# Graph network on one core: in the first graph convolution the dense pass runs four half steps behind the edges

## The edit

All node parts move four half steps (two pair steps) later (`NLAG`), with loops that are two steps longer; GpSimd's shift of the node tiles goes with them. The turning back of the scanned sums (`src_rows` on TensorE, `src_result` on ScalarE) moves from the second to the first half of the same pair step, and SyncE stores them one pair step earlier. ScalarE's and VectorE's opening calls for tile 0 are dropped, since the loop now reaches them.

```diff
+NLAG = 4
@@ tile_at
-            q, h = (half - by) // 2, (half - by) % 2
+            q, h = (half - by - NLAG) // 2, (half - by - NLAG) % 2
@@ SyncE, gcn1
-                        m, i, _ = back(n, j, rounds, 3)
+                        m, i, _ = back(n, j, rounds, 2)
                         if half and not outside(m, NQ):
                             sp.wait_ge(s_mt, m + 1)
...
-                pairs(sp, step, 3, late=1)
+                pairs(sp, step, 2 + NLAG // 2, late=1)
@@ GpSimd, gcn1
+            def shift_nodes(n, j):
+                for half in range(2):
+                    t, u = tile_at(n, j, half, 0)
+                    if not outside(t, ND):
+                        pool.wait_ge(s_nl[u], 16 * (t // 8 + 1))
+                        pool.tensor_tensor(X1[u][:, :, :], X1[u][:, :, :], bnrow[:, 1:2, :].to_broadcast([P, R, C]), ALU.add).then_inc(s_n1, 1)
+
             for n in range(NQ):
...
-                for half in range(2):
-                    t, u = tile_at(n, j, half, 0)
-                    pool.wait_ge(s_nl[u], 16 * (t // 8 + 1))
-                    pool.tensor_tensor(X1[u][:, :, :], X1[u][:, :, :], bnrow[:, 1:2, :].to_broadcast([P, R, C]), ALU.add).then_inc(s_n1, 1)
+                shift_nodes(n, j)
...
+            for n in range(NQ, NQ + NLAG // 2):
+                shift_nodes(n, n % 4)
@@ ScalarE, gcn1
-                    if half:
+                    if not half:
                         src(src_result, 2)
-                    else:
                         src(src_square, 0)
...
-            node_square(0, 0)
-            pairs(act, gcn1, 2)
+            pairs(act, gcn1, 1 + NLAG // 2)
@@ VectorE, gcn1
-            node_centre(0, 0)
-            pairs(dve, gcn1, 3)
+            pairs(dve, gcn1, 2 + NLAG // 2)
@@ TensorE, gcn1
-                    if half:
+                    if not half:
                         src(src_rows, 2)
...
-            pairs(pe, gcn1, 2)
+            pairs(pe, gcn1, 2 + NLAG // 2)
```

## The program it belongs to

```python
def gcn_conv(x, src, dst, deg_inv_sqrt, W, b):
    h = x @ W
    norm = deg_inv_sqrt[src] * deg_inv_sqrt[dst]
    out = segment_sum(h[src] * norm[:, None], dst, num_segments=N)
    return out + b
...
    src = concatenate([edge_index[0], arange(N)])      # self loops
    dst = concatenate([edge_index[1], arange(N)])
    ...
    h = relu(gcn_conv(x, src, dst, dis, W1, b1))       # 64 -> 128
    out = relu(gcn_conv(h, src, dst, dis, W2, b2))     # 128 -> 64
...
    h = maximum(_layernorm(x), 0.0)
    x = x + _L1_gnn_ref(h, edge_index, W1, b1, W2, b2)
```

## Where the time went without the edit

| what | value |
|---|---|
| profiled execution, its time | 3473.94 us |
| its span | 3471.9 us |
| `gcn1`: gathers of the first pair issued | 1607.7 to 1617.4 us |
| start of the first scaling of source rows, pairs 0, 1, 2 | 1623.06, 1639.29, 1656.07 us |
| 1900 to 2100 us: busy PE / VectorE / ScalarE / GpSimd | 131.3 / 178.5 / 106.0 / 151.1 us |
| there, VectorE's idle time before the nodes' reduction L1275, all of it but 0.1 for the square L749 | 12.8 us, 25 reductions |
| gather L569 GF<-e,eidx: mean, and idle before 784 of them | 0.983 us, 226.8 us "issue" |
| shift of a tile by GpSimd, L625 | 1.31 us mean, 1.28 alone |

### Its profile

The page is one execution under the profiler, slowest core; times in us unless marked ns, Lnnn a source line. Parts: engine busy times, 40 slices in busy tenths (PEclk is TensorE's granted clock), DMA queues, the critical chain, the costliest instruction groups (busy, mean ns, idle before and its releaser), DMA issues.

```text
span 3471.9 us, 49266 instructions
## 1 busy us (share of the span) xinstructions
PE 2204.6 (63%) x9074; PEld 1031.4 (30%) x9074; DVE 2705.5 (78%) x6191; ACT 1299.9 (37%) x2406; POOL 2554.2 (74%) x2508
## 2 busy tenths in 40 slices
PE   5981113656665566664666666665778778878776
PEld 1220012222222333332222322222444444444433
DVE  6998778877776777776898888897877777777775
ACT  0003443433332333332455555554433333333333
POOL 4777777777775777776877777774677777777776
PEclk9995555766665666666787777888766665666666
DMA  1116883544443545543555555555322222222221
GB/s 41 26 25 200 294 278 103 138 127 125 125 124 88 81 77 78 81 77 83 114 135 129 131 131 131 128 130 127 65 61 60 62 59 59 60 59 59 57 56 20
DMA packets 359958, 347.58 MB, mean 100 GB/s; under 512 B 163898, under 2 KB 246125, under 8 KB 359880
## 3 DMA queue, kind: packets, MB, share of 16 engines
q1 hardware_dynamic: 284614, 272.64, 25.0%
q0 software_dynamic: 75264, 74.16, 17.6%
q10 hardware_dynamic: 2, 0.00, 0.0%
HBM read 194.66 MB, written 155.75 MB: 101 GB/s over the span
## 4 chain that ended last, share of the span: by engine, by line
POOL 28%; issue 19%; DVE 10%; PE 8%; ACT 2%; DMA 1%; DVEq 1%; ACTq 0%; POOLq 0%; SPq 0%
POOL GF L569 20%; POOL out L643 8%; PE bank L1578 3%; PE bank L1570 2%; DVE HN L1283 2%; DVE xcn L1295 1%; DVE X1S L1225 1%; DVE X1S L1228 1%; ACT sqn L749 1%; ACT HTN L764 1%; DMA GF<-ag,eidx 1%; PE bank L1619 1%; DVE OB L1290 1%; DVE lnn L1275 1%; DVE lns L1241 1%
## 5 line engine op out<-in xcount | busy, mean ns | idle before, releaser
L569 POOL DMA_INDIRECT GF<-e,eidx x784 | 770.4, 983 | 270.6 <-issue 226.8
L643 POOL DMA_INDIRECT out<-XD,sidx x392 | 412.2, 1052 | 130.3 <-issue 116.6
L569 POOL DMA_INDIRECT XD<-in_x,gidx x392 | 389.0, 992 | 159.2 <-issue 126.5
L569 POOL DMA_INDIRECT GF<-ag,eidx x392 | 382.6, 976 | 157.2 <-issue 118.9
L569 POOL DMA_INDIRECT GF<-xx,gidx x392 | 406.1, 1036 | 119.5 <-issue 119.5
L1452 PE MATMUL bank<-ident,HP 128*128 128x128 f32 x196 | 54.6, 434 | 253.7 <-DVE HP L974 253.7
L1436 PE MATMUL bank<-ohc,ohp 128*128 128x392 bf16 x784 | 197.4, 339 | 27.2 <-DVE ohc L915 21.7
L1680 PE MATMUL bank<-ident,ZD 128*65 128x128 f32 x392 | 104.6, 418 | 143.0 <-DVE ZD L1395 143.0
L1688 PE MATMUL bank<-HT,gw 128*64 128x512 f32 x196 | 188.0, 1061 | 0.0
L1690 PE MATMUL bank<-HTD,gw 128*64 128x512 f32 x196 | 187.1, 1057 | 0.0
L625 POOL TENSOR_TENSOR X<-X,bnrow 128x512 f32<-128x512 f32 x98 | 128.3, 1313 | 72.0 <-DMA X<-in_x 71.1
(11 more groups left out here) (264 smaller groups left out, 6161.6 us busy)
## 6 DMA issues: line engine op xcount, KB each, us to landing
xx<-xxt SPq DMA_DIRECT2D x98, 272.0 KB, 4.3
e<-MT SPq DMA_DIRECT2D x196, 128.0 KB, 1.9
xt<-in_x SPq DMA_DIRECT2D x97, 256.0 KB, 4.7
X<-in_x SPq DMA_DIRECT2D x97, 256.0 KB, 4.3
out<-OB SPq DMA_DIRECT2D x97, 256.0 KB, 2.5
hdp<-HDT SPq DMA_DIRECT2D x49, 256.0 KB, 3.1
xs<-GF SPq DMA_DIRECT2D x49, 256.0 KB, 3.1
m1p<-M SPq DMA_DIRECT2D x49, 256.0 KB
```

The lines of the kernel that those rows point to most:

```text
L569: pool.indirect_dma_start(out=dest, out_offset=None, in_=table[:, :], in_offset=bass.IndirectOffsetOnAxis(ap=index, axis=0)).then_inc(land ...
L643: pool.indirect_dma_start(out=out[:, :], out_offset=bass.IndirectOffsetOnAxis(ap=sidx[:, NG - 1 - m, k:k + 1], axis=0), in_=XD[:, NG - 1 - ...
```

## On the chip

Run time went up by 1.1%.

| | before | after |
|---|---|---|
| time, median | 3479.54 us | 3518.36 us (2 runs, 3514.11 and 3522.61) |
| ratio to before | | 1.0113, 95% interval 1.0083 to 1.0143 |
| profiled execution, its time and span | 3473.94, 3471.9 us | 3522.61, 3520.7 us |
| `gcn1`, first gather issued | 1607.73 us | 1614.32 us |
| first gather to first scaling of pair 4 | 83.8 us | 74.8 us |

The kernel is 1.1% slower, about 39 us by the ratio. The two profiles differ by 48.8 us: +6.6 ahead of the stage, -9.0 at its start, +31.5 in its middle, +25.5 at its end, -6.4 in the gap behind it, and 0.6 in the next stage.

A forecast was written before the change was run, and what follows sets the result against it. VectorE was taken to bound the middle of the first graph convolution. The move's +12 us and the shift's -3 us came to +9 us on the profiled time: 3487 us predicted, 8 times in 10 between 3457 and 3510.

The forecast's parts named there:

- The move: First graph convolution: turning the sums back in the first half step costs net +0.25 us, times 48 pairs, +12 us.
- the shift: First graph convolution: running the nodes four half steps later changes its start, end and following gap, together -3 us.
- The copy should delay the square by about 0.5 us in each pair.: First half step: ScalarE's 0.59 us copy of the sums, where ScalarE runs without a gap, delays the nodes' square.
- The second half step may give back 0.2 to 0.4 us.: Second half step: the four transposes no longer stand ahead of the nodes' product on TensorE, giving back 0.2 to 0.4 us.
- The net per pair: Each pair of half steps: the copy's delay less what the second half step gives back, +0.25 us.
- Four half steps with nodes alone: End of the stage: two more steps with nodes alone, 5.7 us a half step, cost +23 us.
- The start: Start of the stage: earlier first scaling, and two steps with edges alone at 11.5 us instead of 16.5, -14 us.
- The forecast 4 us from no longer standing behind the nodes: Start of the stage: edges no longer wait behind nodes, so the first scaling comes some 4 us earlier.
- The gap to the next stage: Behind the last node result: storing the last edges earlier hides about 11 of 14.4 us; with earlier store issue, -12 us.
- the next stage passes the time on: Stage after the first graph convolution: bound by GpSimd, it passes on the time change of the stage before.

## Looking back

### Why the prediction was wrong

The prediction said 3487 us, 8 us more than before (its terms add up to 9): +12 for moving the turning back of the sums and -3 for shifting the dense pass of the nodes. Measured were 3518 us, +39 (ratio 1.0113). Slower was right; both terms were undersized. The move was worth about 27 us and not 12, and the shift +11 and not -3.

**The main cause.** Of the 39 us about 27 (16 to 39 by the two intervals) come from the order of work on TensorE and ScalarE in a pair's first half step. With the four transposes of the sums put behind the nodes' first product, and the copy of the sums behind the nodes' square, the changed kernel lost its excess: 1.0034 of the time before (1.0021 to 1.0048) instead of 1.0113. With the turning back moved in the kernel before, and no shift, it took 1.0061 (1.0037 to 1.0084). With the copy alone put last the changed kernel stayed at 1.0094 (1.0072 to 1.0116), so the transposes ahead of the product are enough to hold the hidden layer and the square behind it. VectorE's wait for that square, in the half step in which it has the least other work before the reduction, went from 0.60 to 1.15 us a pair. TensorE is busy 131 of 200 us there and VectorE 174, yet TensorE's order sets VectorE's time.

**"The copy should delay the square by about 0.5 us in each pair."** This step had the path wrong, and its size (+0.55 us in the mean) came right partly by luck. It rested on one half step, in which ScalarE ran without a gap from the turned nodes to the square. That holds where the product runs at the high clock, in 18 of 42 pairs. In the other 24 ScalarE already idled 0.7 us ahead of the hidden layer, waiting for the product, and so had room for the copy. Such a first half step before and after (L1578 and L1583 are the product, L764 and L772 the hidden layer, L1275 and L1281 the reduction of the square, L1624 the transposes of the sums):

```profile
2015.89 2.08 PE L1578 MATMUL bank<-ZTN,gw 64*128 64x512 f32 x4
...
2018.00 1.26 ACT L764 ACTIVATE HTN<-bank,cols 128x512 f32<-128x512 f32 x2 [0.80 <-PE bank L1578]
...
2019.82 0.69 DVE L1275 TENSOR_REDUCE lnn<-sqn 128x8 f32<-128x512 f32 x1 [1.37 <-ACT sqn L749]
```
```profile
2029.15 1.06 PE L1624 MATMUL bank<-ident,MG 128*128 128x128 f32 x4
...
2030.14 2.08 PE L1583 MATMUL bank<-ZTN,gw 64*128 64x512 f32 x4
...
2032.25 1.26 ACT L772 ACTIVATE HTN<-bank,cols 128x512 f32<-128x512 f32 x2 [0.81 <-PE bank L1583]
...
2034.07 0.69 DVE L1281 TENSOR_REDUCE lnn<-sqn 128x8 f32<-128x512 f32 x1 [2.25 <-ACT sqn L757]
```

After the change ScalarE carries the copy and still idles 0.81 us on the product: the transposes delay the square there, and the copy costs nothing. In 15 of the 42 pairs after, those with a product of 1.13 us, ScalarE has no gap, and copy and transposes hold the hidden layer back by nearly the same time, side by side. The prediction counted the transposes only as a relief of the half step that they left. A kernel with the transposes last and the copy first was not run; that the copy alone would also delay these 15 pairs is read from the trace. The wait rose at either level of the clock, from 0.02 to 0.56 us with a product of 1.13 us and from 1.04 to 1.47 with a slower one, so a lower clock is not what raised it.

**"The second half step may give back 0.2 to 0.4 us."** In that half step the way from the normalised nodes to the reduction got shorter, from 5.83 to 5.32 us in the mean. VectorE's wait there fell by less: to 0.34, from 0.45 and 0.60 in the two profiles of the kernel before and from 0.53 with the shift alone, 0.11 to 0.26 us. VectorE has its own work for most of that time (normalising the source rows, a scan, the cells' copy, a result), and half a microsecond off a chain is worth no more than the wait at its end. Where the product took 1.13 us that wait was 0.09 us before and 0.00 after, where it took longer 1.04 and 0.45. And the product was slow more often: in 32 of 42 pairs after, in 16 and 18 in the two profiles of before. Why is open.

**The net per pair**, forecast +0.25 us, came out at 16.73 - 16.21 = +0.52 against the kernel in which the nodes are shifted and the sums are turned back where they were. The sum of the two waits grew by 0.28 us (1.49 against 1.21), about as forecast, and VectorE's busy time by 0.23 (15.43 against 15.20), which stood in no term. The growth comes from single instructions that are held up beside GpSimd, the nodes' normalisation above all (0.58 us a pair more, and others less), as this pair of the timeline after shows:

```profile
2000.33 2.31 DVE L1289 SCALAR_TENSOR_TENSOR HN<-xcn,lnn 128x512 f32<-128x512 f32 x1
...
2000.81 1.27 POOL L622 TENSOR_TENSOR X<-X,bnrow 128x512 f32<-128x512 f32 x1
```

Between 1700 and 2300 us after, 39 normalisations meet no shift by GpSimd and all take 0.69 us; of the 33 that meet one, 29 take 0.97 to 2.33. The one above takes 2.31 us beside the shift of a node tile, which it outlasts by 0.56. The Trainium skill, "SBUF — State Buffer", section "Who interferes with whom", says that a VectorE instruction with two inputs in SBUF contends with a GpSimd instruction that reads SBUF; this trace agrees. What these meetings cost by themselves is not shown. The kernel with transposes and copy last has the most busy time of all, 15.59 us a pair, and yet a pair step of 16.14, with waits of 0.79 in sum.

**The shift.** It was forecast at -3 us and measured at +11 in the kernel that has it alone (ratio 1.0031, 1.0015 to 1.0048). Four half steps with nodes alone were put at +23 and took +25.5: right. The start was put at -14. The third pair did come 9.3 us earlier, but the next two steps took 18.1 and 17.7 us, and from the first gather to the fifth pair the gain is 9.0 us against one profile of the kernel before and 3.4 against the other. The forecast 4 us from no longer standing behind the nodes came as 0.3: the first scaling is 15.0 us behind the first gather, before 15.3, for it waits for the gathers to land. The gap to the next stage was put at -12 and gave -6.4 (13.2 to 6.8 us): the store and the gathers of the sums went out of it, and the store of the last node tile and the next stage's loads took their place. With about -6, +25.5 and -6.4 the shift comes to +13, beside the +11 measured.

**What holds.** VectorE bounds the stage, the next stage passes the time on (1043.0 and 1043.6 us), and the shift leaves the middle as it was within the scatter: 16.21 us a pair with four half steps, 16.19 with eight, 16.01 and 16.24 in the two profiles of before. Where the first gather of the stage stands, 1604 to 1615 us, was not explained.

### What to carry to other kernels

Before moving a part to another place in the order of an interleaved loop, look for the engine that waits, in several turns of the loop and not in one (here a slack of 0.7 us was missing from the one that was read and present in 24 of 42), and take from each place the wait at the end of the chain, not the length of the chain: a relief is worth at most that wait, while a delay in a place without slack counts in full. Put what nobody waits for soon (here a turned sum) behind what the bounding engine waits for, on every engine that both pass through; one engine mended alone may show nothing. Skewing two streams against each other adds steps in which one of them runs alone, and pays only if those steps together cost less than the full ones they replace; here an edge step and a node step took 23.7 us, a full one 16.2, and the hidden gap of 6.4 us was to be had once.

### What the runs showed of the hardware

The nodes' first product, four matmuls, takes 1.13 us in some half steps and 2.08 in others of the same kernel. The granted clock is 1.00 under the first and 0.50 under the second, TensorE's two levels of 2.4 and 1.2 GHz; values between stand where the level changes under way. The mean granted clock is 0.74 to 0.85 in the stretches of 200 us. In the first half step of the kernel before 18 of 42 pairs have a product of 1.13 to 1.15 us and wait 0.02 us at the reduction behind it; the other 24, with 1.59 to 2.08 us, wait 1.04. So even an engine that is busy 65% of the time costs the bounding one about 1 us in more than half of the pairs. With the turning back moved into that half step these waits became 0.56 and 1.47 us.
